# Attention tiles of head groups 2 and 3 turned by VectorE block transposes and DMA moves

### What is the reference?

```python
Q, K, V = (x @ W.T + b).reshape(B, L, 16, 8).transpose(0, 2, 1, 3)        # for each of Wq, Wk, Wv
scores = einsum('bhld,bhrd->bhlr', Q, K) * scale
scores = scores + einsum('bhld,lrd->bhlr', Q, rel_k)                       # rel_k = relative_k[rel_pos]
attn = softmax(scores, axis=-1)
out = einsum('bhlr,bhrd->bhld', attn, V) + einsum('bhlr,lrd->bhld', attn, rel_v)
out = out.transpose(0, 2, 1, 3).reshape(B, L, D) @ Wo.T + bo
```

### Which lines change?

Tiles 0 and 1 go through TensorE as before, one copied by ScalarE and one by VectorE. For tiles 2 and 3 VectorE transposes 32x32 blocks in place of that (spin), into a new buffer TD, and SyncE issues 16 DMAs per step (move), each of 32 partitions x 1 KB, that bring each block to its partitions in PT. The layout of PT is changed for this. One reciprocal instruction serves two tiles. The order of the value products, the projections of the next batch element and the query copies is shifted, and the sums over relative values are gathered in two halves for each block.

```diff
-        PT = sb("PT", [P, SLOTS, NCHUNK, NROW, 2 * P])
+        PT = sb("PT", [P, SLOTS, 2, NROW, NROW, NCHUNK, QUAD])
+        TD = sb("TD", [P, 2, NROW, 2, NCHUNK, QUAD])
-        ORM = sb("ORM", [P, NH, BLOCK])
+        ORM = sb("ORM", [P, NH, HALF])
...
+            def move(t):                                     # SyncE
+                p = t // 2
+                sp.wait_ge(S["spun"], 2 * (t + 1))
+                if p >= SLOTS:
+                    sp.wait_ge(S["ov"], ROUNDS * ((p - SLOTS) // 2 + 1))
+                for a in range(NROW):
+                    for g in range(NROW):
+                        sp.dma_start(PT[QUAD * a:QUAD * (a + 1), p % SLOTS, t % 2, g, 2:NROW, :, :], TD[QUAD * g:QUAD * (g + 1), t % 2, a, :, :, :])\
+                            .then_inc(S["moved_odd" if t % 2 else "moved_even"], 16)
+            for t in range(STEPS):
+                b, m = t // NSTEP + 1, t % NSTEP - FIRST_MASK + 1
+                if b < NB and m == -1:
+                    query_out(b)
+                if b < NB and 0 <= m < MASKS:
+                    query_copies(b, m)
+                move(t)
...
             def turn(n, r):                                  # TensorE
                 pe.wait_ge(S["norm"], NROW * t + r + 1)
-                if r < 2:
-                    pe.wait_ge(S["prob"], NROW * t + r + 3)
-                else:
-                    pe.wait_ge(S["pt_act" if r == 2 else "pt_dve"], 2 * t + 1)
+                pe.wait_ge(S["prob"], NROW * t + r + 3)
...
             def relative_values(t):
+                pe.wait_ge(S["moved_odd" if t % 2 else "moved_even"], 16 * MOVES * (h + 1))
...
                     turn(n, 0)
                     turn(n, 1)
                 if phase == 1 and k >= 0:
+                    values(k, 0)
+                    gather(k, 0)
                     relative_values(4 * k + 2)
                     relative_values(4 * k + 3)
                 elif phase == 2 and k >= 0:
                     values(k, 1)
-                elif phase == 3 and k >= 0:
-                    values(k, 3)
+                    values(k, 2)
+                elif phase == 3:
+                    if n < STEPS:
+                        next_piece(n)
+                    if k >= 0:
+                        values(k, 3)
+                        gather(k, 1)
                 elif phase == 0:
                     if k >= 0:
                         output(k)
-                    if n < STEPS:
-                        next_piece(n)
-                if 1 <= n <= STEPS:
-                    turn(n, 2)
-                    turn(n, 3)
-                if phase == 1 and k >= 0:
-                    values(k, 0)
-                elif phase == 2 and k >= 0:
-                    values(k, 2)
-                elif phase == 3 and k >= 0:
-                    gather(k)
-                elif phase == 0 and 0 <= k + 1 < BLOCKS:
-                    relative_values(4 * k + 4)
-                    relative_values(4 * k + 5)
+                    if 0 <= k + 1 < BLOCKS:
+                        relative_values(4 * k + 4)
+                        relative_values(4 * k + 5)
...
             for n in range(STEPS + 5):                       # ScalarE
-                if 1 <= n <= STEPS:
-                    keep(n, 0)
                 if n < STEPS:
                     exponent(n, 0)
                     exponent(n, 1)
                 if 1 <= n <= STEPS:
-                    keep(n, 2)
+                    keep(n, 0)
...
+            def invert(n, pair):                             # VectorE
+                dve.wait_ge(S["prob"], NROW * n + 2 * pair + 2)
+                both = slice(2 * pair, 2 * pair + 2)
+                dve.reciprocal(inv_sum[:, n % 2, both], row_sum[:, n % 2, both]).then_inc(S["inv"], 1)
...
+            def spin(n, r):
+                t = n - 1
+                dve.wait_ge(S["norm"], NROW * t + r + 1)
+                if r == 2 and t > 1:
+                    dve.wait_ge(S["moved_odd" if t % 2 else "moved_even"], 16 * MOVES * (t // 2))
+                dve.transpose(seen(TD[:, t % 2, 0, r - 2, 0, 0:1], [[QUAD, NCHUNK], [2 * NCHUNK * QUAD, NROW], [1, QUAD]]),
+                              PROB[:, t % 2, r, :].rearrange("p (c a k) -> p c a k", c=NCHUNK, a=NROW)).then_inc(S["spun"], 1)
...
             for n in range(STEPS + 5):
+                if 1 <= n <= STEPS:
+                    invert(n - 1, 1)
+                h = (n - 5) // 2 if n % 4 == 1 else (n - 4) // 2
+                if 1 <= n % 4 <= 2 and 0 <= h < HALVES:
+                    own_rows(h)
                 if n < STEPS:
                     greatest(n, 0)
+                    greatest(n, 1)
                 if 1 <= n <= STEPS:
+                    spin(n, 2)
                     keep(n, 1)
                 if n < STEPS:
-                    greatest(n, 1)
+                    invert(n, 0)
                 if n % 4 == 0 and n >= 8:
                     add_output(n // 4 - 2)
                 if n < STEPS:
-                    invert(n, 0)
+                    greatest(n, 2)
                     next_piece(n, 0)
+                    greatest(n, 3)
                 if 1 <= n <= STEPS:
-                    keep(n, 3)
-                if n < STEPS:
-                    greatest(n, 2)
-                    invert(n, 1)
-                    greatest(n, 3)
-                    invert(n, 2)
-                h = (n - 4) // 2 if n % 4 == 0 else (n - 3) // 2
-                if n % 4 < 2 and 0 <= h < HALVES:
-                    own_rows(h)
+                    spin(n, 3)
                 if n < STEPS:
                     next_piece(n, 1)
-                    invert(n, 3)
```

More of the change, by code:

```diff
@@ L72 @@
 SLOTS = 3
+FARC = 2
+MOVES = NROW * NROW
 NEAR = 2
@@ L81 @@
 MASKS = 2 * HPR
-FIRST_MASK = 6
+FIRST_MASK = 7
 WCOLS = [("qkv", 3 * D), ("conv_w", TAPS), ("conv_b", 1), ("norm1", 1), ("norm2", 1), ("gate_b", 1),
@@ L174, in hybrid_block @@
         VP = sb("VP", [P, 2, NCHUNK, NH, HD])
-        VC = sb("VC", [P, 2, NCHUNK, NH, HD])
+        VC = sb("VC", [P, 2, NCHUNK - FARC, NH, HD])
         ps = ctx.enter_context(nc.psum_tensor("ps", [P, 8, SEQ], F32))
@@ L191, in hybrid_block @@
           lg_mm lg top g_e top_2 rows g_mm cols gated map_mm map y_mm moe
-          proj q_out qs_first qs_second qs_in pieces qr_dve qr proj_out tables ov_zero scores max prob inv norm tr pt_act pt_dve or_ orm ov acc ovs y2 xo wo_zero wo_in stored""".split()
+          proj q_out qs_first qs_second qs_in pieces qr_dve qr proj_out tables ov_zero scores max prob inv norm tr pt_act pt_dve spun moved_even moved_odd or_ orm ov acc ovs y2 xo wo_zero wo_in stored""".split()
         S = {n: sem("s_" + n) for n in names}
@@ L208, in pieces_by @@
             b = min(n // NSTEP, NB - 1)
-            return len(PIECES) * (b + 1) + (n % NSTEP // 4 if b + 1 < NB else 0)
+            return len(PIECES) * (b + 1) + (min((n % NSTEP + 1) // 4, len(PIECES)) if b + 1 < NB else 0)
         @block.sync
@@ L231, in _, with query_out @@
                                            ap=[[HD, P], [1, NVDIST * HD]])).then_inc(S["rv_in"], 16)
-            for b in range(NB):
+            def query_out(b):
                 sp.wait_ge(S["proj_out"], len(PIECES) * b + 1)
@@ L239, in _, with query_copies @@
                 sp.dma_start(q_all, QB[:, :]).then_inc(S["q_out"], 16)
[L240 to L250, removed]
+            def query_copies(b, m):
+                k, i = m // HPR, m % HPR
+                if b and m == 0:
+                    sp.wait_ge(S["q_out"], 16 * (b + 1))
+                if b:
+                    sp.wait_ge(S["qr"], HPR + MASKS * (b - 1) + m)
+                to = XN[:, 0, :] if b else PROB[:, k, i, :]
+                for u in range(2):
+                    head = HPR * (2 * k + u) + i
+                    sp.dma_start(to[PAIR * u:PAIR * (u + 1), :],
+                                 bass.AP(tensor=q_all.tensor, offset=head * HD * SEQ, ap=[[0, GQ], [SEQ, HD], [1, SEQ]]))\
+                        .then_inc(S["qs_in" if b else "qs_second" if k else "qs_first"], 16)
@@ L252, in _ @@
+            query_out(0)
+            sp.wait_ge(S["q_out"], 16)
+            for m in range(MASKS):
+                query_copies(0, m)
+            for t in range(STEPS):
[5 more added lines that the diff above has]
+                move(t)
             for b in range(NB):
@@ L360, in _ @@
                 for r in range(NROW):
-                    pool.wait_ge(S["inv"], NROW * n + r + 1)
+                    pool.wait_ge(S["inv"], 2 * n + r // 2 + 1)
                     prob = PROB[:, n % 2, r, :]
@@ L466, in next_piece @@
             def next_piece(n):
[L468 to L471, removed]
+                b, i = n // NSTEP, n % NSTEP // 4
+                if b + 1 < NB and n % 4 == 3 and i < len(PIECES):
+                    if n > 3:
+                        pe.wait_ge(S["orm"], 2 * (P // QUAD) * ((n - 3) // 4))
                     project_piece(b + 1, PIECES[i], 7)
@@ L493, in scores @@
```

(71 more changed lines are left out.)

### What does the profiler show before the change?

How to read it: one execution, slowest core, us unless ns; L and a number is a source line. 1 busy time by engine, 2 the same in 40 slices (tenths; PEclk the granted TensorE clock), 3 DMA queues, 4 the chain that set the end, 5 groups by cost and what they waited for, 6 DMA issues and landing times.

```text
span 702.9 us, 22652 instructions
## 1 busy us (share of the span) xinstructions
PE 584.4 (83%) x9932; PEld 361.7 (51%) x9932; DVE 460.4 (65%) x1009; ACT 351.6 (50%) x802; POOL 364.4 (52%) x356
## 2 busy tenths in 40 slices
PE   3623969757168999999999999999999999999746
PEld 1201424343045665667666567666566676656615
DVE  1699853455347876676867657787767777766363
ACT  1952573404036555465665556656546566545240
POOL 4591450020066668565676765667756566555130
PEclk9976999969569999999999999999999999999986
DMA  6032000000400011100101100001110000000001
GB/s 170 0 60 122 1 4 0 0 1 15 119 1 17 18 48 32 33 3 4 33 19 46 32 19 3 7 29 35 45 33 3 4 3 3 4 2 3 3 1 60
DMA packets 7506, 18.17 MB, mean 26 GB/s; under 512 B 1146, under 2 KB 1208, under 8 KB 7152
## 3 DMA queue, kind: packets, MB, share of 16 engines
q1 hardware_dynamic: 6960, 16.54, 7.6%
q0 software_dynamic: 448, 0.17, 0.6%
HBM read 14.58 MB, written 2.16 MB: 24 GB/s over the span
## 4 chain that ended last, share of the span: by engine, by line
PE 75%; DVE 13%; ACT 4%; issue 3%; DMA 3%; SPq 1%; POOL 1%; DVEq 0%; POOLq 0%
PE ps L528 17%; PE ps L513 13%; PE ps L484 10%; PE ps L569 9%; PE ps L552 7%; PE ps L383 2%; PE ps L578 2%; PE ps L585 2%; PE ps L386 2%; PE ps L415 2%; DVE XN L776 2%; PE ps L445 2%; PE ps L450 1%; PE ps L446 1%; DVE QVK L788 1%
## 5 line engine op out<-in xcount | busy, mean ns | idle before, releaser
L363 POOL TENSOR_TENSOR PROB<-PROB,inv_sum 128x512 f32<-128x512 f32 x256 | 262.0, 1040 | 164.5 <-DVE inv_sum L964 164.5
L734 ACT ACTIVATE PROB<-ps,neg_max 128x512 f32<-128x512 f32 x256 | 174.4, 684 | 115.0 <-DVE neg_max L960 115.0
L960 DVE TENSOR_REDUCE neg_max<-ps 128x1 f32<-128x512 f32 x256 | 172.7, 678 | 14.6 <-PE ps L513 13.2
L970 DVE COPY PT<-ps 128x512 f32<-128x512 f32 x128 | 88.5, 691 | 91.0 <-PE ps L528 89.0
L528 PE MATMUL ps<-ident,PROB 128*128 128x128 f32 x1024 | 140.8, 280 | 3.8 <-DVE PT L970 1.7
L528 PEld LDWEIGHTS ps<-ident,PROB 128*128 128x128 f32 x1024 | 111.4, 141 | 57.3 <-POOL PROB L363 31.0
L741 ACT ACTIVATE PT<-ps 128x512 f32<-128x512 f32 x128 | 76.0, 594 | 106.0 <-PE ps L528 104.9
L513 PE MATMUL ps<-RK,QR 64*32 64x512 f32 (+11 forms) x2048 | 99.6, 491 | 16.5 <-POOL QR L353 16.5
L513 PEld LDWEIGHTS ps<-RK,QR 64*32 64x32 f32 x2048 | 32.0, 107 | 74.5 <-issue 70.6
L552 PE MATMUL ps<-PT,RV 128*32 128x64 f32 x3328 | 54.9, 220 | 7.8 <-issue 5.2
L964 DVE RECIPROCAL inv_sum<-row_sum 128x1 f32<-128x1 f32 x256 | 40.2, 157 | 29.3 <-ACT PROB L734 29.3
(11 more groups left out here) (163 smaller groups left out, 608.3 us busy)
## 6 DMA issues: line engine op xcount, KB each, us to landing
XN<-q_all SPq DMA_DIRECT2D x48, 128.0 KB
RV<-relv_all SPq DMA_DIRECT2D x1, 2560.0 KB, 13.1
PROB<-q_all SPq DMA_DIRECT2D x16, 128.0 KB
WL<-weights_in SPq DMA_DIRECT2D x1, 1060.0 KB, 10.5
X<-x_in SPq DMA_DIRECT2D x4, 256.0 KB, 4.2
q_all<-QB SPq DMA_DIRECT2D x4, 256.0 KB, 2.2
out<-X SPq DMA_DIRECT2D x4, 256.0 KB, 2.5
W<-weights_in SPq DMA_DIRECT2D x1, 708.5 KB, 13.3
```

What stands on the lines that cost most here:

```text
L363: pool.tensor_tensor(prob, prob, inv_sum[:, n % 2, r:r + 1].to_broadcast([P, SEQ]), ALU.mult).then_inc(S["norm"], 1)
L734: act.activation(PROB[:, n % 2, r, :], ps[:, bank_of(n, r), :], ACT.Exp, bias=neg_max[:, n % 2, r:r + 1], accum_out=row_sum[:, n % 2, r:r ...
L960: dve.tensor_reduce(neg_max[:, n % 2, r:r + 1], ps[:, bank_of(n, r), :], AX_X, ALU.max, negate=True).then_inc(S["max"], 1)
L970: dve.tensor_copy(PT[:, t // 2 % SLOTS, :, r, P * (t % 2):P * (t % 2 + 1)], ps[:, 2 * PAIRS[n % 3][2] + r % 2, :].rearrange("p (c q) -> p ...
```

### How fast was the old version?

| | |
|---|---|
| median of 3 runs | 700.3 us (697.37 to 702.49) |
| the profiled execution | 704.61 us, its span 702.9 us |
| busy, share of the span | PE 83%, PEld 51%, DVE 65%, ACT 50%, POOL 52% |
| chain that ended last, by engine | PE 75%; DVE 13%; ACT 4%; issue 3%; DMA 3% |
| the same by line, in the attention | L528 17%; L513 13%; L484 10%; L569 9%; L552 7% |
| L528, TensorE transposes | 1024 of 280 ns, 140.8 us busy |
| L741, ScalarE copy of a transposed tile | 128 of 594 ns, 76.0 us busy |
| L964, VectorE reciprocals | 256 of 157 ns, 40.2 us busy |
| L363, GpSimd multiply of a tile | 256 of 1040 ns, 262.0 us busy |
| DMA issues by SyncE in the attention | 4 of QB to q_all, 64 of query copies |

### What did the forecast say?

SyncE was to bound the loop at 6.4 us a step, just above TensorE's 6.16; saving 0.78 us from 7.18, 50 us in all, gave 650 us, plus 5 us for late moves: 655 us, range 632 to 770 us.

### Faster or slower?

The edit cost 41.7% of the run time.

| | before | after |
|---|---|---|
| median | 700.88 us (697.37 to 702.49) | 992.1 us (990.78 to 995.12, 4 runs) |
| ratio | | 1.417, 95% interval 1.411 to 1.424 |
| span of the profiled execution | 702.9 us | 991.0 us |
| busy, share of the span | PE 83%, DVE 65%, ACT 50%, POOL 52% | PE 61%, DVE 49%, ACT 31%, POOL 37% |
| TensorE transposes | 1024, 140.8 us | 512, 74.5 us |

The kernel is 291 us slower. Every engine has a smaller share of a longer span. The page of after shows what took their place; these are its chain by engine and by line, the new and the reduced groups of instructions (busy us, mean ns, then idle before them), and the new row of DMA issues. L265 is the DMA issue in `move`, L253 a query copy, L578 the relative values, L984 the greatest of each row, L553 the transposes, L1004 the block transpose.

A forecast was written before the change was run, and what follows sets the result against it.

The forecast's parts named there:

- 0.36 us of SyncE for a move, 5.8 us a step: SyncE's queue: 0.32 us for a plain SBUF copy plus 0.04 us per move, 16 moves a step.
- its bad cases: SyncE's moves at input-load price, 0.45 us: about 740 us; at query-copy price: near 900 us; slower by over 1%: 0.40.
- the added gap of 0.04 us: SyncE's queue: query copies in a row take 0.61 us each against 0.57 us alone, so 0.04 us added per move.
- The bad case: SyncE's moves cost what query copies do: 10.4 us a step, near 900 us; chance of slower by over 1%: 0.40.
- the gain with SyncE out of the way: TensorE in the attention loop: eight transposes fewer, 1.02 us a step, 65 us over 64 steps, leaving 6.16 us a step.
- VectorE was said to stay under TensorE: VectorE in the loop: block transposes at 678 ns each, some 0.4 us a step more from 65% of span, under TensorE.
- The waits on late moves: Relative values of a group's last tile follow one step behind its block transposes; 5 us added for moves landing late.

### Why was the prediction wrong?

**The main cause.** The kernel got slower by 291 us because SyncE had to issue sixteen DMAs per step, and one issue of such a move takes 0.59 us plus a gap of 0.04 us, or 10.1 us a step, where a whole step had taken 7.18 us. In the chain of waits SyncE's issues of moves are 64% of the span. With a quarter of the instructions for the same bytes the kernel took 634.7 us; with the same instructions for a quarter of the bytes it took 990.0 us; with no moves 628.8 us. So of the 363 us between the change with its moves and the change without them, 357 us go with the count of instructions. The Trainium skill says in DMA: Bandwidth & Descriptors, section Rules for kernel authors, that many small transfers should be coalesced, since under 64 KB one pays mostly overhead. These runs agree: moves of 8 KB and of 32 KB took the same 0.59 us of the issuing queue, and moves of 128 KB took 0.60 us.

**The step that failed: 0.36 us of SyncE for a move, 5.8 us a step.** From it the prediction had SyncE at 6.4 us a step, just above TensorE, and a gain of 50 us. A move measured 0.634 us with its gap, 0.27 us more, or 4.4 us a step. I took the price from the copy of QB to DRAM, 0.32 us, which stood alone in its queue. With the moves sent to DRAM in place of SBUF, the first one after a pause took 0.30 us, the ones right behind it 0.42 us, and into SBUF the moves took 0.59 us. So 0.12 us of the error is that the moves follow each other without a pause, and 0.17 us is that they end in SBUF. With four moves per step into SBUF the first after each pause took 0.46 to 0.54 us and the others 0.60 us.

The trace before had two runs of copies that follow each other and end in SBUF, and they differ: the sixteen query copies took 0.61 us each with their gaps, the four input loads 0.45 us. The first was close to the moves, and the prediction used both only for its bad cases. Nothing in that trace said which of the two the moves would resemble. That the moves are plain copies, and the query copies have repeated rows, was no reason for the lower price. Only the added gap of 0.04 us held: the 0.57 us that was put down to a query copy alone is the time of each of the sixteen without its gap.

**The bad case was described, but held too unlikely and too cheap.** With the price of the query copies it gave 10.4 us a step and near 900 us, which already lies outside the stated range. The step measured 11.5 us: 10.1 us of moves at the median, 0.5 us of query copies, and 0.8 us that the prediction had at nothing. This last term is 69 single issues of 0.8 to 1.9 us, 52 us together above the median. Each of them overlaps with a 16 KB DMA packet of instructions. The two buffers of TD were not the reason: from 209 to 950 us SyncE waited 2.5 us for turned blocks.

**What held: the gain with SyncE out of the way.** The prediction took 1.02 us a step off TensorE, 65 us in all, and left it 6.16 us a step. With four moves in place of sixteen the kernel was 65.0 us faster than before, and without moves 70.9 us, with 6.12 us a step. TensorE's transposes lost 70 us of busy time there (140.8 to 70.7 us). No run leaves out the new order alone, so its share of the gain is not shown, and that 65.0 us comes so close is in part luck: the waits on moves and the other parts of the change are in it too, and the limit was no longer TensorE's alone.

**What held in part: VectorE.** A block transpose took 704 ns where 678 ns were estimated. But VectorE was said to stay under TensorE. Without moves it is busy 91 of 100 us, and stands in 27% of the chain against 13% before. With four moves the chain from 400 to 418 us runs over VectorE and ScalarE with nothing of TensorE in it, where before it ran over TensorE alone. So VectorE, with ScalarE behind it, already sets the pace in parts of the loop. What that costs no run separates.

**The waits on late moves**, sized at 5 us. With four moves per step they and the issues together are worth 634.7 - 628.8 = 5.9 us. With sixteen, TensorE waited 211 us for moves. Since a move lands 1.8 us after its issue (2.1 us with four), I read this as SyncE's issue rate seen from TensorE's side. The Trainium skill, Perfetto Trace Analysis, section DMA Instruction — HWDGE (DVE, Sync), says that the recorded time of a DMA instruction ends when the issuing queue is free, and that moving the data is not in it. The trace agrees, with 0.59 us recorded and 1.8 us to landing.

**The clock looks like an effect here.** The mean granted clock fell from 0.938 to 0.784 with sixteen moves, where TensorE was busy for 61% of the span, and its matmuls took longer (relative values 272 ns against 220 ns). From 290 to 390 us it was 0.77, a mix of the two levels, against 1.00, the upper level of 2.4 GHz, before the change and with four moves or none. TensorE's own lines are at most 13% of the chain with sixteen moves, so it was not what set the time. No run held the clock fixed.

**What stays open.** No run shows why an issue takes longer right behind another, why one into SBUF takes 0.17 us longer than one into DRAM when the input loads into SBUF take only 0.42 us, or by what path an instruction packet and a long issue go together. Splitting the moves over two issuing queues was not tried.

### What carries over to other kernels?

Count DMA instructions per step and multiply by what one costs the queue that issues them, before counting bytes; here 16 x 0.63 us was more than the whole step. Take that price from copies that follow each other without a pause, with the same source and destination kinds, and not from one that stands alone. Where the trace has several such rows that differ, as it had here with 0.45 and 0.61 us, let the forecast rest on the dearest until a run has measured the copy itself. If the product is over the step time, look for a way to put the same bytes into fewer instructions: a move of 128 partitions cost the queue as much as one of 32. The kernel with four moves shows that price but is no replacement for this one, as it leaves the blocks on the partitions on which VectorE turned them.

### What did the runs show of the hardware?

- A DMA issue by SyncE from SBUF to SBUF, right behind another, took 0.59 us for 32 rows of 256 bytes, 0.59 us for 32 rows of 1 KB, and 0.60 us for 128 rows of 1 KB, each with a gap of about 0.04 us. From SBUF to DRAM, with 32 rows of 1 KB, it took 0.42 us.
- After a pause in the queue the issue was shorter: 0.46 to 0.54 us for 128 rows of 1 KB into SBUF, 0.30 us for 32 rows of 1 KB to DRAM. A copy of 128 rows of 2 KB to DRAM took 0.32 us after a pause, 0.34 us among copies to DRAM and 0.46 us among moves into SBUF.
- Input loads from DRAM to SBUF took 0.42 us each in a row of four, query copies from DRAM to SBUF 0.57 us.
- All 69 issues over 0.75 us in the kernel with sixteen moves overlapped with a 16 KB instruction packet of queue q8, and so did all 69, 25 and 65 such moves in the three variants with moves. Of the other moves of the changed kernel 56 of 955 did.
- Landing took 1.8 us for 8 KB and for 32 KB, 2.1 us for 128 KB; landings overlap.
- A 32x32 block transpose of 128x512 float32 on VectorE took 704 ns, close to a copy out of PSUM (660 to 691 ns).
